# Attention scores on the full TensorE array, one tile at a time, in a cross-attention and FP4 FFN kernel

## The edit

- A score is a matmul over all 128 rows. A slot of the stack holds three planes: q of head r = 0 (zeros in rows 48 to 127), q of head r = 1 (in rows 64 to 111), and k of both heads. GpSimd zeroes the stack once, at the start.
- TensorE's order in a step: score 0, transpositions of tile 0, projection piece, score 1, transpositions of tile 1.
- The stack has three slots in place of four, by number of the quad of heads; the ring of score tiles has 14 places in place of 16.
- The work on the weights starts at steps of its own (`WEIGHT_BEGIN`) and is split anew over VectorE, GpSimd and ScalarE; their loads stand at other places in SyncE's order; one load of x is issued earlier.

```diff
-    RING = 16
+    RING = 14
...
-        stack = sb("stack", [P, 4, 2, 2, S], F32R)
+        SLOTS = 3
+        stack = sb("stack", [P, SLOTS, 2, 3, S], F32R)
...
-        WEIGHT_OPS = {(B - 2, 16 + i): i for i in range(12)}
-        WEIGHT_OPS.update({(B - 1, 2 + i): 12 + i for i in range(12)})
-        WEIGHT_OPS.update({(B - 1, 14 + i * 4 // 3): 24 + i for i in range(12)})
-        WEIGHT_POOL = {(b, s + 1): i // 4 for (b, s), i in WEIGHT_OPS.items() if i % 4 == 3}
+        WEIGHT_BEGIN = [(B - 2, 16), (B - 2, 20), (B - 2, 24), (B - 1, 1), (B - 1, 4), (B - 1, 7), (B - 1, 11), (B - 1, 14), (B - 1, 18)]
...
# SyncE
-                    wait(sp, score_ready, TILES * (m - 2) + STEPS * (h + 1))
+                    wait(sp, score_ready, STEPS * (2 * m + h - SLOTS + 1))
...
                 planes_k(2 * b + 1)
-                stack_octet(2 * b + 1, 1)
+                if last:
+
+                    sp.wait_ge(k_low, N_OCT)
+                    weights_in(range(5, 6))
+                stack_octet(2 * b + 1)
...
                     planes_q(2 * b + 3)
+                    if not has_next2(b):
+
+                        sp.wait_ge(q_ready, N_OCT)
+                        sp.wait_ge(q_low, N_OCT)
+                        weights_in(range(3, 5))
                     bias_again(b, 3)
                 else:
-
-                    sp.wait_ge(q_ready, N_OCT)
-                    sp.wait_ge(q_low, N_OCT)
-                    sp.wait_ge(k_low, N_OCT)
-                    weights_in(range(3, PIECES))
+                    weights_in(range(6, PIECES))
...
# GpSimd
+            def weights_scale(z):
+
+                pool.wait_ge(gw_max, z + 1)
+                wait(pool, gw_q, z - 3)
+                pool.tensor_scalar(w_s[:, z % 4, :], w_am[:, z % 4, :], -1.0 / 6.0, -MIN_SCALE, ALU.mult, ALU.min)
+                pool.tensor_scalar(w_r[:, z % 4, :], w_am[:, z % 4, :], TIE_DOWN / 6.0, MIN_SCALE, ALU.mult, ALU.max).then_inc(gw_scaled, 1)
+
             def weights_piece(z):
 
-                y, t = wq(z), wt(z)
+                y = wq(z).rearrange("p (n k) -> p n k", k=BLOCK)
                 pool.wait_ge(gw_y, z + 1)
-                pool.tensor_tensor(y, y, t, ALU.add).then_inc(gwp_step, 1)
-                pool.wait_ge(gwp_step, 2 * z + 1)
-                pool.tensor_tensor(y, y, t, ALU.subtract).then_inc(gwp_step, 1)
-                pool.wait_ge(gwp_step, 2 * z + 2)
-                y = y.rearrange("p (n k) -> p n k", k=BLOCK)
                 pool.tensor_tensor(y, y, w_s[:, z % 4, :].unsqueeze(2).to_broadcast([P, WPC // BLOCK, BLOCK]), ALU.mult).then_inc(gw_q, 1)
 
+            pool.memset(stack[:, 0, :, :, :].bitcast(F32), 0.0).then_inc(stack_zero, 1)
             rstd_of(0)
+            pool.memset(stack[:, 1:SLOTS, :, :, :].bitcast(F32), 0.0).then_inc(stack_zero, 1)
...
# ScalarE
+            def weights_abs(z):
+
+                act.wait_ge(gw_mul, z + 1)
+
+                wait(act, gw_y, z if z < 3 else z - 1)
+                act.activation(wt(z), wq(z), ACT.Abs, scale=PULL).then_inc(gw_abs, 1)
...
# VectorE: weights_op(i), two or more instructions a step, becomes weights_max (step 0 of a piece), weights_over (2), weights_round (4)
+            def weights_round(z):
+
+                y = wq(z)
+                dve.wait_ge(gw_abs, z + 1)
+                dve.scalar_tensor_tensor(y, wt(z), MAGIC, y, ALU.max, ALU.add).then_inc(gw_up, 1)
+                dve.wait_ge(gw_up, z + 1)
+                dve.scalar_tensor_tensor(y, wt(z), MAGIC, y, ALU.max, ALU.subtract).then_inc(gw_y, 1)
...
# TensorE
-            def scores(b, S_):
+            def scores(b, S_, r):
 
                 n, o, s = place(b, S_)
                 h, kk, tt = parts(s)
-                if s % 8 == 0:
-                    pe.wait_ge(stacked[2 * o + h], stacked_count(2 * o + h, b + 1))
-                for r in range(2):
-                    j = 2 * S_ + r
-                    wait(pe, biased, b * 2 * TILES + j - back_of(j) + 1)
-                for r in range(2):
-                    rows = slice(64 * r, 64 * r + 48)
-                    pe.matmul(ps_score[:, SCORE_BANK[2 * S_ + r], :], q_stack[rows, 2 * o + h, kk, tt * P:(tt + 1) * P],
-                              k_stack[rows, 2 * o + h, kk, :], start=True, stop=True).then_inc(score_ready, 1)
+                quad = 2 * n + h
+                j = 2 * S_ + r
+                if s % 8 == 0 and r == 0:
+                    pe.wait_ge(stacked[quad % SLOTS], stacked_count(quad))
+                wait(pe, biased, b * 2 * TILES + j - back_of(j) + 1)
+                pe.matmul(ps_score[:, SCORE_BANK[j], :], stack[:, quad % SLOTS, kk, r, tt * P:(tt + 1) * P],
+                          stack[:, quad % SLOTS, kk, 2, :], start=True, stop=True).then_inc(score_ready, 1)
...
                 for S_ in range(2 * STEPS):
-                    scores(b, S_)
+                    scores(b, S_, 0)
                     transpose_tile(b, S_, 0)
                     heavy(b, S_, 0)
+                    scores(b, S_, 1)
                     transpose_tile(b, S_, 1)
                     heavy(b, S_, 1)
                     light(b, S_)
```

More of the change, by code:

```diff
@@ L86, in xattn_ffn @@
         neg_half = sb("neg_half", [P, NT])
-        att = sb("att", [P, 30912])
+        att = sb("att", [P, 29888])
         used = [0]
@@ L146, in xattn_ffn @@
         qh, ql, kh, kl = q_hl[:, 0, :], q_hl[:, 1, :], k_hl[:, 0, :], k_hl[:, 1, :]
-        stack = sb("stack", [P, 4, 2, 2, S], F32R)
-        q_stack, k_stack = stack[:, :, :, 0, :], stack[:, :, :, 1, :]
+        SLOTS = 3
+        stack = sb("stack", [P, SLOTS, 2, 3, S], F32R)
         planes = nc.dram_tensor("qk_planes", [8, 2, 3, D, S], F32, kind="Internal").ap()
         GU = 2 * I
-        w_gu_high = stack[:, 0:2, :, :, :].rearrange("p a x k s -> p (a x k s)")[:, 0:EC * GU].rearrange("p (c n) -> p c n", c=EC)
+        w_gu_high = stack[:, (2 * N_OCT - 3) % SLOTS, :, :, :].rearrange("p x k s -> p (x k s)")[:, 0:EC * GU].rearrange("p (c n) -> p c n", c=EC)
         w_gu_low = sb("w_gu_low", [P, EC, GU], F32R)
@@ L244, in xattn_ffn @@
         k_high, k_low = sem("k_high"), sem("k_low")
-        stacked = [sem(f"stacked{i}") for i in range(4)]
+        stacked = [sem(f"stacked{i}") for i in range(SLOTS)]
+        stack_zero = sem("stack_zero")
         q_plane, k_plane = sem("q_plane"), sem("k_plane")
@@ L258, in xattn_ffn @@
         g_in = [sem(f"g_in{i}") for i in range(6)]
-        gw_step, gw_y = sem("gw_step"), sem("gw_y")
-        gwp_step, gw_q = sem("gwp_step"), sem("gw_q")
+        gw_max, gw_scaled, gw_rec, gw_mul = sem("gw_max"), sem("gw_scaled"), sem("gw_rec"), sem("gw_mul")
+        gw_abs, gw_up, gw_y, gw_q = sem("gw_abs"), sem("gw_up"), sem("gw_y"), sem("gw_q")
         gwT_ready, gwT_taken = sem("gwT_ready"), sem("gwT_taken")
@@ L339, in xattn_ffn, with pieces_at @@
                       31: (8, M0)}
-        WEIGHT_OPS = {(B - 2, 16 + i): i for i in range(12)}
-        WEIGHT_OPS.update({(B - 1, 2 + i): 12 + i for i in range(12)})
-        WEIGHT_OPS.update({(B - 1, 14 + i * 4 // 3): 24 + i for i in range(12)})
-        WEIGHT_POOL = {(b, s + 1): i // 4 for (b, s), i in WEIGHT_OPS.items() if i % 4 == 3}
+        WEIGHT_BEGIN = [(B - 2, 16), (B - 2, 20), (B - 2, 24), (B - 1, 1), (B - 1, 4), (B - 1, 7), (B - 1, 11), (B - 1, 14), (B - 1, 18)]
+        def pieces_at(b, S_, later):
+            return [z for z in range(PIECES) if WEIGHT_BEGIN[z] == (b, S_ - later)]
         def row_tiles(n):
@@ L381, in first_rows, with stacked_count @@
                         head = 2 * kk + r
-                        eng.dma_start(stack[64 * r + D * i:64 * r + D * (i + 1), 0, kk, qk, :].bitcast(F32),
+                        eng.dma_start(stack[64 * r + D * i:64 * r + D * (i + 1), 0, kk, 2 if qk else r, :].bitcast(F32),
                                       (q_hl, k_hl)[qk][D * head:D * (head + 1), part, :].bitcast(F32)).then_inc(stacked[0], 16)
-        def stacked_count(slot, loads):
-            return 64 * loads + (320 if slot == 0 else 0)
+        def stacked_count(quad):
+            return 64 * (quad // SLOTS + 1) + (320 if quad % SLOTS == 0 else 0)
         @block.sync
@@ L437, in _, with stack_quad, stack_octet @@
             heads = planes.rearrange("(x r) k i d s -> r k (i d) x s", r=2)
-            def stack_quad(o, h, qk):
-                slot = 2 * o + h
+            def stack_quad(m, h, qk):
+                slot = (2 * m + h) % SLOTS
                 for r in range(2):
-                    sp.dma_start(stack[64 * r:64 * r + 48, slot, :, qk, :].bitcast(F32),
+                    sp.dma_start(stack[64 * r:64 * r + 48, slot, :, 2 if qk else r, :].bitcast(F32),
                                  heads[r, qk, :, 2 * h:2 * h + 2]).then_inc(stacked[slot], 16)
-            def stack_octet(m, o):
+            def stack_octet(m):
                 wait(sp, q_plane, 48 * (m + 1))
@@ L450, in stack_octet, with planes_free @@
                 for h in range(2):
```

(66 more changed lines are left out.)

## The computation

```python
x = x + attention(layernorm(x), ctx, ctx, bias, mask)      # B=8, S=512, E=256, 16 heads of 16
#   scores = einsum('bhtd,bshd->bhts', q * 16**-0.5, k) + bias; masked keys to -inf
#   attn = softmax(scores); out = einsum('bhts,bshd->bthd', attn, v); out @ out_proj_w.T + out_proj_b
x = x + ffn(layernorm(x))                                   # fp4 blocks of 16 along the last dim
#   h = silu(fp4(x) @ fp4(w_gate).T) * (fp4(x) @ fp4(w_up).T); fp4(h) @ fp4(w_down).T   # I = 704
```

## Where the time went without the edit

| | before |
|---|---|
| median of 3 runs | 1007.13 us (1006.93 to 1008.59) |
| profiled execution, its own time | 1008.37 us |
| its span | 1006.6 us |
| PE busy | 926.6 us (92%) |
| DVE busy | 723.3 us (72%) |
| ACT busy | 611.8 us (61%) |
| POOL busy | 483.2 us (48%) |
| chain that ended last, PE's share | 78% |
| score matmuls (L1245) from 100 to 600 us | 382 |

### Its profile

The page is one execution under the profiler, slowest core; times in us unless marked ns, Lnnn a source line. Parts: engine busy times, 40 slices in busy tenths (PEclk is TensorE's granted clock), DMA queues, the critical chain, the costliest instruction groups (busy, mean ns, idle before and its releaser), DMA issues.

```text
span 1006.6 us, 20421 instructions
## 1 busy us (share of the span) xinstructions
PE 926.6 (92%) x6740; PEld 661.5 (66%) x6740; DVE 723.3 (72%) x1897; ACT 611.8 (61%) x1139; POOL 483.2 (48%) x466
## 2 busy tenths in 40 slices
PE   5598999999999999999999999489879999999997
PEld 4365666666666666666666665256557888788885
DVE  2567667666666656666665597398669999999995
ACT  3176767767666766766766676277745555555542
POOL 5476856766676685667667568286500000000000
PEclk9599999999999999999999999799999999999999
DMA  5675334342352433444235242510000000000000
GB/s 168 191 203 146 96 76 117 93 109 66 104 137 61 102 105 67 115 106 99 78 92 150 61 96 78 120 30 2 1 2 6 17 22 16 16 16 16 21 16 27
DMA packets 50778, 76.48 MB, mean 76 GB/s; under 512 B 5248, under 2 KB 22016, under 8 KB 50688
## 3 DMA queue, kind: packets, MB, share of 16 engines
q1 hardware_dynamic: 50432, 75.06, 28.8%
q10 hardware_dynamic: 256, 0.26, 0.1%
HBM read 45.16 MB, written 29.36 MB: 74 GB/s over the span
## 4 chain that ended last, share of the span: by engine, by line
PE 78%; DVE 5%; ACT 5%; issue 5%; DMA 2%; SPq 2%; POOL 2%; ACTq 0%; DVEq 0%; POOLq 0%
PE psum L1152 27%; PE psum L1291 11%; PE psum L1245 9%; PE psum L1503 9%; PE psum L1485 4%; PE psum L1487 4%; PE psum L1486 4%; PE psum L1174 4%; PE psum L1207 3%; PE psum L1184 2%; DVE att L1008 2%; ACT att L718 1%; DMA x<-in_x_dram 1%; SPq L382 1%; ACT att L725 1%
## 5 line engine op out<-in xcount | busy, mean ns | idle before, releaser
L1008 DVE CUSTOM_DVE_ANT_0 att<-psum,att 128x512 f32<-128x512 f32 x512 | 337.6, 686 | 210.7 <-PE psum L1245 209.4
L590 POOL TENSOR_TENSOR att<-att,neg_max 128x512 f32<-128x512 f32 x308 | 322.0, 1059 | 225.0 <-DVE neg_max L1008 224.2
L1152 PE MATMUL psum<-ident,att 128*128 128x128 f32 (+1 forms) x2576 | 394.1, 283 | 24.0 <-ACT att L718 11.3
L718 ACT ACTIVATE att<-psum 128x512 f32<-128x512 f32 x512 | 299.8, 596 | 188.5 <-PE psum L1152 187.9
L1152 PEld LDWEIGHTS psum<-ident,att 128*128 128x128 f32 (+1 forms) x2576 | 289.8, 142 | 136.1 <-issue 70.8
L1245 PE MATMUL psum<-stack 48*128 48x512 f32 x512 | 130.0, 503 | 39.1 <-DVE neg_max L1008 32.2
L725 ACT ACTIVATE att<-att,neg_max 128x512 f32<-128x512 f32 x204 | 146.6, 719 | 18.2 <-DVE neg_max L1008 18.2
L1291 PE MATMUL psum<-att 128*32 128x256 f32 x2048 | 125.1, 385 | 0.0
L1245 PEld LDWEIGHTS psum<-stack 48*128 48x128 f32 x512 | 49.1, 185 | 100.3 <-DVE neg_max L1008 51.8
L1503 PE MATMUL psum<-att 128*128 128x256 f32 (+1 forms) x384 | 97.9, 388 | 2.8 <-ACT att L839 2.8
L1291 PEld LDWEIGHTS psum<-att 128*32 128x32 f32 x2048 | 60.4, 110 | 45.6 <-ACT att L718 8.2
(11 more groups left out here) (97 smaller groups left out, 984.5 us busy)
## 6 DMA issues: line engine op xcount, KB each, us to landing
stack<-qk_planes SPq DMA_DIRECT2D x124, 192.0 KB, 5.0
qk_planes<-k_hl SPq DMA_DIRECT2D x48, 256.0 KB
qk_planes<-q_hl SPq DMA_DIRECT2D x48, 256.0 KB
att<-in_fside_1xSxS_dram SPq DMA_DIRECT2D x32, 256.0 KB, 2.8
att<-in_ctx_dram SPq DMA_DIRECT2D x8, 512.0 KB, 6.7
out_dram<-att SPq DMA_DIRECT2D x32, 128.0 KB, 1.7
x<-in_x_dram SPq DMA_DIRECT2D x1, 3072.0 KB, 13.4
x<-in_x_dram SPq DMA_DIRECT2D x2, 512.0 KB, 5.8
```

The lines of the kernel that those rows point to most:

```text
L590: pool.tensor_tensor(prob[:, slot, :], prob[:, slot, :], neg_max[:, slot:slot + 1].to_broadcast([P, S]), ALU.subtract).then_inc(less_pool, 1)
L718: act.activation(probT[:, u % 2, 2 * kk + r, :, (tt % 2) * P:(tt % 2 + 1) * P], src.rearrange("p (c t) -> p c t", c=SC), ACT.Exp, scale=1. ...
L1008: dve.tensor_tensor_reduce(out=prob[:, slot, :], in0=ps_score[:, SCORE_BANK[2 * S_ + r], :], in1=bias_m[:, tt, :], scale=-1.0, scalar=BIG, ...
L1152: return pe.transpose(out_, in_, ident[:, :])
```

## A guess before measuring

The prediction took TensorE to set the pace in attention, about 2.6 us a step. From 1007 us it took 13 (score pairs), 5 (waits), 13 (weight pieces 3 and 4) and 5 (other weight work), giving 971 us, between 950 and 990.

## On the chip

Faster: a run takes 4.4% less time than it did.

The changed kernel takes 963.51 us (962.33 to 963.95, four runs) against 1007.86 us of the kernel before beside it: a ratio of 0.9557, 95% interval 0.954 to 0.9574. The prediction said 971 us, from 950 to 990.

The account below looks back on a forecast made before the run.

Parts of the forecast that it names:

- The price of a pair of scores: Attention steps on TensorE: pair falls from 0.58 to 0.53 us, saving 0.05 us a step, 13 us over 256 steps.
- The waits of the order: Attention: a tile at a time spreads scores and transpositions, each score awaiting one bank; 5 us of ScalarE and VectorE waits saved.
- The weight piece at the start of the last batch: Last batch's start: issuing pieces 3 and 4 a few steps earlier removes VectorE's 16.29 us wait; 13 us saved.
- 13 + 5 = 18 us: Weights: 13 us from issuing pieces 3 and 4 earlier; 5 us from earlier last pieces and one GpSimd pass replacing three.
- Zeroing on GpSimd "costs about nothing": Kernel start: zeroing memory on GpSimd lies under the start's DMAs, so costs about nothing.
- The rival that a full score between transpositions costs 0.43 us or more: Attention steps: each step grows by about 0.3 us, 75 us over 256 steps, whole 1064 us; chance of slower 0.09.

## Afterwards

### Why the prediction was right in the whole, and where its steps missed

The main cause of the measured gain, 1007.9 to 963.5 us, is the scores: full-height matmuls, in an order a tile at a time, make 30 us of the 44 (27 us by the spans of the profiled executions). With both put back (48-row pairs ahead of the transpositions) and all else kept, the kernel took 993.3 us, and its regular batch 83.36 us as before the change, against 80.07 us. The gain comes in two steps of about the same size. Full height with the old order took 978.4 us, 14.9 us less; its regular batch was 1.55 us shorter. The order on top made another 14.9 us and 1.74 us a batch (by the spans of the profiled executions the two steps are 9.5 and 17.3 us). The order without full height took 1096.7 us, 103 us more than the old order. So the two are not separate terms: the order is open only to a score that alone costs much less than the old pair.

**The price of a pair of scores.** The prediction put the old pair at 0.58 us and the new one at 0.23 + 0.30 = 0.53 us, a gain of 13 us in all. The old figure was right. The new one is wrong in both directions. Between full transpositions a full score costs 0.24 us, so the pair costs 0.47. Right behind the values' matmuls of 32 columns the first score costs 0.43 us, so the pair costs 0.67; there are eight such places a batch. TensorE's own saving is 24 steps at 0.11 us less 8 at 0.09, 1.9 us a batch or 15 us in all. That this comes close to the 13 us forecast is luck: a price too high in 24 of 32 steps nearly made up for one that was not seen in the other 8. The 0.30 us was the price of the first full-height matmul of the FFN behind six transpositions, and the last of those six fills only 64 columns:

```profile
857.21 0.27 PE L1152 MATMUL psum<-ident,att 128*64 128x128 f32 x1
```

In the attention all transpositions ahead of a score are 128*128, so the place was not like the one that it stood for; that the 64 columns make the difference, no run here tests alone.

**The waits of the order.** I estimated 5 us saved in waits on ScalarE and VectorE. This term was mis-sized: of the 27 to 30 us of the scores, 12 to 15 us are left beside TensorE's 15. The direction named was right, the size was guessed and not read. In the chain of a regular batch ScalarE's part is 5.1 us in the kernel before, 9.9 us with full scores still in pairs, and 3.0 us in the changed kernel. So full height alone lets ScalarE come into TensorE's way, and the order takes it out again. Together the scores made 27 to 30 us, where 18 were forecast. Whether it is the even spread or the single bank that a score now waits for, no run here separates.

**Why the 48-row form is dear.** It takes 0.42 us and stretches the four transpositions behind it from 0.44 to 0.59 us, alone or in a pair; a full score between full-height work takes 0.24 us and stretches nothing. The Trainium skill, TensorEngine Tiling (Array Packing), section Key Properties, says that a change of tiling mode drains TensorE. The traces agree that a change of shape costs time, and not with 48 rows alone: a full score is dear too (0.43 us) behind the values' 32-column matmuls, and in the FFN of the kernel before, six transpositions behind a 64-row matmul take 0.81 us where six at 0.11 would take 0.66, the same 0.15 us more.

```profile
856.68 0.81 PE psum L1152 x6
857.48 0.30 PE psum L1485
```

That what passes in this time is a drain, no run here shows.

**The weight piece at the start of the last batch.** Predicted 13 us with at most 1 us left of the wait; the wait fell from 16.29 to 0.76 us. With the loads of pieces 3 and 4 put back alone the kernel took 973.1 us, 9.6 us more; VectorE then waited 8.48 us and not 16.29; in that kernel the pieces are issued ahead of the last stacks, where the old one had them behind. TensorE's mean granted clock from 610 to 620 us was then 0.72, against 1.00 in the changed kernel. The rest of the last two batches' gain was not separated: with the scores put back but the weights' new plan kept they took 86.1 and 78.8 us, against 88.7 and 94.3 us before the change, 18.1 us less in all. By the medians everything outside the scores made 1007.86 - 993.33 = 14.5 us; with the zeroing's loss added and the x load's gain taken off (both below), about 17 us of it is left for the weights. So the weights made 17 to 18 us, where 13 + 5 = 18 us were forecast; of the two terms the first is nearer 10 us (the 9.6 above) and the second, by difference, nearer 8.

**Zeroing on GpSimd "costs about nothing".** Wrong: it costs 7.5 us. With the second zeroing moved behind the low parts of k and q the kernel took 956.05 us and its first score started at 26.1 us in place of 33.6 us. I had set GpSimd's time against the DMAs of the start and not against VectorE, whose normalisation of the first rows took 7.29 us beside the 5.22 us of zeroing and 2.14 us without it; the chain to the first score runs through it. TensorE, kept standing for 5.20 us meanwhile, then had a mean granted clock of 0.52 from 14 to 21 us, against 1.00 with the zeroing moved, and that made the other 2.4 us. The Trainium skill, SBUF — State Buffer, section Who interferes with whom, says that GpSimd and a VectorE instruction such as tensor_scalar in a mode of two ports block each other for a whole instruction; the trace agrees with its 7.29 against 2.14 us.

**The x load**, which the prediction did not price, brought 5.5 us: put back behind the planes, the kernel took 969.0 us, VectorE waited 8.64 us for x, and the first batch was 6.5 us longer. It covered most of what the zeroing lost.

So the total lies 7.5 us below the forecast of 971 us: the scores' gain was 9 to 12 us larger, the weights' about as forecast, and two terms, the zeroing that was put at nothing (+7.5 us) and the x load (-5.5 us), nearly cancel, which is luck too. The rival that a full score between transpositions costs 0.43 us or more did not come about: that is the price of the 48-row score, and of the full one only behind the values.

### What to carry to other kernels

Before dividing TensorE's array to run two small matmuls together, set the price of the pair, with what it does to the instruction behind it, against two full-height matmuls with zero rows; here two at 0.24 us beat a pair at 0.58 us, except behind 32-column matmuls (0.67 us), and a matmul that is cheap alone can be spread so that the evacuating engine keeps up. Take such a price from a place whose neighbours have the same shape, rows and columns both, and ask of every place in the loop whether it has them. When work is moved to an engine "that has time", look at which instructions of its neighbours run in the same stretch (here four on VectorE took 7.29 us in place of 2.14 us), and try both parts of a change together and apart: here one part alone made the kernel 103 us slower.

### What the runs showed of the hardware that was not expected

A 48-row matmul of 512 columns cost 0.42 us and 0.15 us in the four transpositions behind it, the same whether one or two of them ran side by side, while a 128-row one cost 0.24 us. The 128-row one cost 0.43 us too where the matmuls ahead of it had 32 columns, and 0.15 us was also lost in transpositions behind a 64-row matmul. Zeroing 128x6144 numbers on GpSimd (5.22 us) held four VectorE instructions for the whole of it, 7.29 us in place of 2.14 us, and a zeroing of 2.66 us held one of 0.23 us for 2.65 us.
